# One edge loop, two orders: TensorE's sums, transposes and projections, and ScalarE's copies to match

### Which function is being tuned?

```python
ke = layer_norm(x_edge @ Wke); ve = layer_norm(x_edge @ Wve)          # per head
rel_k = layer_norm(concat([ke, k[:, src]], -1) @ relk_W + relk_b)
qk = sum(q[:, dst] * rel_k, -1) / 4.0
lse = log(segment_sum(exp(qk), dst))                                  # with the running maximum
rel_v = layer_norm(concat([ve, v[:, src]], -1) @ relv_W + relv_b)
agg = segment_sum((qk - lse[dst])[..., None] * rel_v, dst)
z = layer_norm(relu(agg @ z_W + z_b))
x = layernorm(x + z)
```

### Which lines change?

TensorE's list: the first half of the sums moves ahead of the transposes; the first projection (y, group c-1) and, ahead of it, the transpose of the scores at the end of a batch move to the end; and the second projection (u) first waits until TensorE's own matmuls that expand the queries of this turn have signalled. ScalarE's list: the squares come right behind the first Relu and belong to group c-2 now; the copy of the sums' first half comes ahead of the copy of the transposed features; the copy of the second half moves ahead of the exponential for y and the logarithm for z; the copy of the transposed scores goes behind them.

```diff
@@ -1134,6 +1134,7 @@
                     elif x == 1:
                         pe.wait_ge(s_oht, 1)
                     nc.tensor.matmul(misc, t["nfeat"][:], feat[:, kb, (x % BATCH) * GE:(x % BATCH + 1) * GE], start=True, stop=True).then_inc(s_ohtp, 1)
+                sums(c - 10, i, loop, 0)
                 if is_group(c, loop):
                     n, k = UNROLL * i + c, c % EA
                     pe.wait_ge(s_ea[k], 16 * use(c, i, EA) if loop or c < GROUPS - 1 else 16 * use(c, i, EA) + 16)
@@ -1144,25 +1145,6 @@
                     for j in range(TILES):
                         last = nc.tensor.transpose(eat_ps[:, j * P:(j + 1) * P], ea[:, k, j, :], ident[:])
                     last.then_inc(s_tr, 1)
-                sums(c - 10, i, loop, 0)
-                x = c - 1
-                if is_group(x, loop):
-                    n = UNROLL * i + x
-                    pe.wait_ge(s_eat, n + 1)
-                    if loop or x >= 1:
-                        pe.wait_ge(s_ysq, n)
-                    project(x, i, 0, y_ps, s_y)
-                x = c - 10
-                if is_batch_end(x, loop):
-                    n, ng = UNROLL * i + x, groups_in(x, loop)
-                    x0 = x - (ng - 1)
-                    pe.wait_ge(s_qk, n + 1)
-                    pe.wait_ge(s_eat, UNROLL * i + c + 1 if is_group(c, loop) else GROUPS)
-                    if loop or x >= BATCH:
-                        pe.wait_ge(s_qktc, batch(x, i))
-                    h0 = x0 % HR
-                    src = hh[:, h0:h0 + ng, :, :, 2 * C].rearrange("p g t h -> p (g t h)")
-                    nc.tensor.transpose(eat_ps[0:H * TILES * ng, 0:P], src, ident[:]).then_inc(s_qkt, 1)
                 x = c - 5
                 if is_group(x, loop):
                     n, k, kb = UNROLL * i + x, x % QR, (x // BATCH) % FB
@@ -1185,7 +1167,27 @@
                     n = UNROLL * i + x
                     if loop or x >= 1:
                         pe.wait_ge(s_p, n)
+                    if loop or 5 <= c < GROUPS + 5:
+                        pe.wait_ge(s_qx, UNROLL * i + c - 4)
                     project(x, i, 2 * HC, u_ps, s_u)
+                x = c - 10
+                if is_batch_end(x, loop):
+                    n, ng = UNROLL * i + x, groups_in(x, loop)
+                    x0 = x - (ng - 1)
+                    pe.wait_ge(s_qk, n + 1)
+                    pe.wait_ge(s_eat, UNROLL * i + c + 1 if is_group(c, loop) else GROUPS)
+                    if loop or x >= BATCH:
+                        pe.wait_ge(s_qktc, batch(x, i))
+                    h0 = x0 % HR
+                    src = hh[:, h0:h0 + ng, :, :, 2 * C].rearrange("p g t h -> p (g t h)")
+                    nc.tensor.transpose(eat_ps[0:H * TILES * ng, 0:P], src, ident[:]).then_inc(s_qkt, 1)
+                x = c - 1
+                if is_group(x, loop):
+                    n = UNROLL * i + x
+                    pe.wait_ge(s_eat, n + 1)
+                    if loop or x >= 1:
+                        pe.wait_ge(s_ysq, n)
+                    project(x, i, 0, y_ps, s_y)
             every(pe, body, GROUPS + 10)
 
         @block.scalar
@@ -1207,13 +1209,20 @@
                     if loop or x >= 2:
                         act.wait_ge(s_qx, n - 1)
                     nc.scalar.activation(oht[:, x % 2, :], misc, ACT.Relu).then_inc(s_oht, 1)
+                x = c - 2
+                if is_group(x, loop):
+                    n = UNROLL * i + x
+                    act.wait_ge(s_y, n + 1)
+                    if loop or x >= 2:
+                        act.wait_ge(s_yv, n - 1)
+                    nc.scalar.activation(ysq[:, x % 2, :, :].rearrange("p (b t) c -> p b (t c)", b=2), y_ps, ACT.Square).then_inc(s_ysq, 1)
+                copy_sums(c - 10, i, loop, 0)
                 if is_group(c, loop):
                     n = UNROLL * i + c
                     act.wait_ge(s_tr, n + 1)
                     if loop or c >= 4:
                         act.wait_ge(s_u, n - 3)
                     nc.scalar.activation(eat[:, c % 4, :], eat_ps, ACT.Copy).then_inc(s_eat, 1)
-                copy_sums(c - 10, i, loop, 0)
                 x = c - 5
                 if is_group(x, loop):
                     n, k = UNROLL * i + x, x % PR
@@ -1221,13 +1230,6 @@
                     if loop or x >= ZR:
                         act.wait_ge(s_z, n - ZR + 1)
                     nc.scalar.activation(z[:, x % ZR, :, 0:2 * H, 0:C], p[:, k, :, :, :, 0:C].rearrange("p t h k c -> p t (h k) c"), ACT.Square).then_inc(s_psq, 1)
-                x = c - 1
-                if is_group(x, loop):
-                    n = UNROLL * i + x
-                    act.wait_ge(s_y, n + 1)
-                    if loop or x >= 2:
-                        act.wait_ge(s_yv, n - 1)
-                    nc.scalar.activation(ysq[:, x % 2, :, :].rearrange("p (b t) c -> p b (t c)", b=2), y_ps, ACT.Square).then_inc(s_ysq, 1)
                 x = c - 3
                 if is_group(x, loop):
                     n = UNROLL * i + x
@@ -1242,6 +1244,21 @@
                     if loop or x >= OR:
                         act.wait_ge(s_agg, 2 * (n - OR) + 2)
                     nc.scalar.activation(oh[:, x % OR, :, :].rearrange("p j n -> p (j n)"), misc, ACT.Relu).then_inc(s_oh, 1)
+                copy_sums(c - 10, i, loop, 1)
+                x = c - 3
+                if is_group(x, loop):
+                    n = UNROLL * i + x
+                    act.wait_ge(s_yl, n + 1)
+                    if loop or x >= 2:
+                        act.wait_ge(s_p, n - 1)
+                    nc.scalar.activation(yr[:, x % 2, :, :], yln[:], ACT.Exp, scale=-0.5).then_inc(s_yr, 1)
+                x = c - 7
+                if is_group(x, loop):
+                    n = UNROLL * i + x
+                    act.wait_ge(s_z, n + 1)
+                    if loop or x >= 1:
+                        act.wait_ge(s_zw, n)
+                    nc.scalar.activation(zln[:], zs[:, x % WR, :, 0:2 * H], ACT.Ln, bias=t["eps_c"][:, 0:1], scale=1.0 / D).then_inc(s_zl, 1)
                 x = c - 10
                 if is_batch_end(x, loop):
                     b, kb, ng = batch(x, i), (x // BATCH) % 2, groups_in(x, loop)
@@ -1249,21 +1266,6 @@
                     if loop or x // BATCH >= 2:
                         act.wait_ge(s_qst[kb], 16 * (2 * i + (x // BATCH) // 2))
                     nc.scalar.activation(qkt[0:H * TILES * ng, kb, :], eat_ps[0:H * TILES * ng, 0:P], ACT.Copy).then_inc(s_qktc, 1)
-                x = c - 3
-                if is_group(x, loop):
-                    n = UNROLL * i + x
-                    act.wait_ge(s_yl, n + 1)
-                    if loop or x >= 2:
-                        act.wait_ge(s_p, n - 1)
-                    nc.scalar.activation(yr[:, x % 2, :, :], yln[:], ACT.Exp, scale=-0.5).then_inc(s_yr, 1)
-                x = c - 7
-                if is_group(x, loop):
-                    n = UNROLL * i + x
-                    act.wait_ge(s_z, n + 1)
-                    if loop or x >= 1:
-                        act.wait_ge(s_zw, n)
-                    nc.scalar.activation(zln[:], zs[:, x % WR, :, 0:2 * H], ACT.Ln, bias=t["eps_c"][:, 0:1], scale=1.0 / D).then_inc(s_zl, 1)
-                copy_sums(c - 10, i, loop, 1)
                 x = c - 7
                 if is_group(x, loop):
                     n = UNROLL * i + x
```

More of the change, by code:

```diff
@@ L1265, in body @@
                     nc.scalar.activation(zln[:], zs[:, x % WR, :, 0:2 * H], ACT.Ln, bias=t["eps_c"][:, 0:1], scale=1.0 / D).then_inc(s_zl, 1)
-                copy_sums(c - 10, i, loop, 1)
+                x = c - 10
+                if is_batch_end(x, loop):
+                    b, kb, ng = batch(x, i), (x // BATCH) % 2, groups_in(x, loop)
+                    act.wait_ge(s_qkt, b + 1)
+                    if loop or x // BATCH >= 2:
+                        act.wait_ge(s_qst[kb], 16 * (2 * i + (x // BATCH) // 2))
+                    nc.scalar.activation(qkt[0:H * TILES * ng, kb, :], eat_ps[0:H * TILES * ng, 0:P], ACT.Copy).then_inc(s_qktc, 1)
                 x = c - 7
```

### What did one profiled run look like?

One profiled execution on the slowest core, in us unless ns is written; L12 is line 12 of the kernel. 1 busy time (PEld: TensorE's weight loads), 2 busy tenths in 40 slices (PEclk: granted clock), 3 DMA queues, 4 the chain that ended last, 5 costly groups with the idle time before them and its releaser, 6 DMA issues. The chain is left out here.

```text
span 3155.8 us, 76074 instructions
## 1 busy us (share of the span) xinstructions
PE 2886.3 (91%) x18870; PEld 2534.1 (80%) x18870; DVE 2924.6 (93%) x3387; ACT 2300.8 (73%) x5276; POOL 2438.3 (77%) x2622
## 2 busy tenths in 40 slices
PE   4558999999999999999999999999999999996935
PEld 3326989899898999999888888889899999884723
DVE  5667999999999999999999999999999999996837
ACT  1335778888888888888788888788888888884516
POOL 7366888888888888888888888888888888883761
PEclk9778999999999999999999999999999999998957
DMA  3256888888888888888888888888888888886532
GB/s 72 74 153 191 252 245 252 255 253 254 253 254 253 254 251 254 256 256 252 250 249 251 250 252 251 252 250 248 259 249 254 255 255 255 253 251 202 145 89 66
DMA packets 660921, 715.95 MB, mean 227 GB/s; under 512 B 97993, under 2 KB 554430, under 8 KB 660469
## 3 DMA queue, kind: packets, MB, share of 16 engines
q1 hardware_dynamic: 568201, 499.33, 50.3%
q0 software_dynamic: 84896, 211.42, 26.0%
q10 hardware_dynamic: 7756, 4.43, 0.6%
HBM read 482.62 MB, written 231.46 MB: 226 GB/s over the span
## 5 line engine op out<-in xcount | busy, mean ns | idle before, releaser
L1301 POOL DMA_INDIRECT e_rows<-node_table,e_gcol x1564 | 1962.3, 1255 | 436.4 <-issue 421.6
L1123 PE MATMUL banks<-w_edge,e_eat 128*128 128x240 f32 x6256 | 1398.7, 367 | 3.8 <-DVE e_p L1399 3.1
L1123 PEld LDWEIGHTS banks<-w_edge,e_eat 128*128 128x128 f32 x6256 | 1190.2, 190 | 93.5 <-DVE e_p L1399 3.4
L1116 PE MATMUL banks<-e_h,e_oh 128*128 128x248 f32 x3128 | 820.4, 385 | 20.6 <-ACT e_agg L1200 11.1
L1200 ACT ACTIVATE e_agg<-banks 128x496 f32<-128x496 f32 x782 | 456.7, 584 | 415.1 <-PE banks L1116 332.8
L1411 DVE TENSOR_REDUCE e_zs<-e_z 128x96 f32<-128x1440 f32 x391 | 641.9, 1642 | 0.2
L1116 PEld LDWEIGHTS banks<-e_h,e_oh 128*128 128x128 f32 x3128 | 532.8, 190 | 70.7 <-issue 16.7
L1399 DVE TENSOR_TENSOR e_p<-banks,e_yr 128x960 f32<-128x960 f32 x391 | 449.7, 1150 | 16.1 <-issue 7.4
L1379 DVE TENSOR_TENSOR e_p<-e_p,e_rows 128x960 f32<-128x960 f32 x391 | 449.8, 1150 | 0.0
L1416 DVE TENSOR_TENSOR e_h<-e_p,e_zw 128x960 f32<-128x960 f32 x391 | 448.6, 1147 | 1.2 <-POOL e_zw L1314 1.2
L1426 DVE TENSOR_REDUCE e_yvar<-e_ysq 128x64 f32<-128x960 f32 x391 | 447.4, 1144 | 0.0
(11 more groups left out here) (413 smaller groups left out, 2678.0 us busy)
## 6 DMA issues: line engine op xcount, KB each, us to landing
tile_sums<-e_agg SPq DMA_DIRECT2D x391, 496.0 KB
e_q<-q_by_rank SPq DMA_DIRECT2D x1564, 96.0 KB
e_ea<-in_edge_attr SPq DMA_DIRECT2D x390, 256.0 KB
e_rows<-node_table,e_gcol POOLq DMA_INDIRECT x1564
edge_lse<-t_lse_sb SPq DMA_DIRECT2D x14, 448.0 KB
edge_qk<-e_qkt SPq DMA_DIRECT2D x130, 48.0 KB
node_table<-n_tb SPq DMA_DIRECT2D x24, 240.0 KB
n_x<-in_x SPq DMA_DIRECT2D x24, 128.0 KB
```

Source lines behind the costliest of these rows:

```text
L1116: last = nc.tensor.matmul(agg_ps[:, (j % 2) * AW:(j % 2 + 1) * AW], oh[:, x % OR, j, :], hh[:, x % HR, j, :, :].rearrange("p h e -> p (h e ...
L1123: last = nc.tensor.matmul(out_ps[:, j // 2, (j % 2) * 2 * HC:(j % 2 + 1) * 2 * HC], eat[:, x % 4, j * P:(j + 1) * P], t["w_edge"][:, at:at ...
L1301: g.indirect_dma_start(out=rows[:, k, j, :], out_offset=None, in_=table, in_offset=bass.IndirectOffsetOnAxis(ap=gcol[:, kb, at:at + 1].bit ...
```

### What were the times without the change?

| what | before |
|---|---|
| median of 3 runs | 3144.72 us (3141.08 to 3164.45) |
| profiled execution: its time, its span | 3157.64 us, 3155.8 us |
| TensorE matmul busy | 2886.3 us, 91% |
| VectorE busy | 2924.6 us, 93% |
| ScalarE busy | 2300.8 us, 73% |
| GpSimd busy | 2438.3 us, 77% |
| ScalarE's copy of the sums (L1200), mean of one | 584 ns, 782 of them |
| ScalarE idle just before that copy | 415.1 us, of which 332.8 put down to the sums' matmuls (L1116) |
| mean granted TensorE clock | 0.962 |

### What happened to the run time?

Change in run time: +17.5%.

| what | before | after |
|---|---|---|
| median of 10 runs | 3160.68 us (3141.08 to 3183.71) | 3715.17 us (3693.73 to 3738.24) |
| ratio, 95% interval | | 1.175 (1.170 to 1.180) |
| profiled span | 3155.8 us | 3735.4 us |
| TensorE matmul busy | 2886.3 us, 91% | 3036.4 us, 81% |
| VectorE busy | 2924.6 us, 93% | 2957.9 us, 79% |

What follows compares the result with a forecast made beforehand. The prediction took TensorE and VectorE as both full in the loop, and added a TensorE wait of 0.14 us times 391 groups, 55 us, to the kernel before, giving 3200 us, range 3120 to 3280.

Steps and rivals of the forecast that it cites:

- the side: Whole kernel: slower by over 1%, chance 0.60; within 1% had 0.32, faster by over 1% had 0.08.
- the cause that I gave: TensorE between the sums' halves: waits about 0.2 us per group for ScalarE's first-half copy, 55 us in all.
- the wait on its own queries is free, since the second half's matmuls lie between: TensorE ahead of the second projection: waiting for its query matmuls' signal costs nothing, covered by the sums' second half.
- The term that I had reckoned with: Sums' second half: ScalarE's copy done after 2.40 us, TensorE there after 2.38; with signal and weight load, 0.14 us times 391.
- the change has hardly a source of gain: Full TensorE and VectorE lose no instruction; idle time could return some 8 us over the loop, perhaps 15 more elsewhere.

### Why the prediction fell short

The measured time is 3715 us, 17.5% over the 3161 us of before. I had predicted 3200 us, with a range of 3120 to 3280: the side was right, the size was not, and the cause that I gave is not the one, so that the side came out was luck.

**The main cause is the added wait of TensorE for the signal of its own query matmuls, because that signal comes up to 3.5 us after they end (at 95%).** In the trace of the changed kernel it is 2.17 us behind their recorded end in the median (0.01, 2.2 and 3.4 us in turns), and in the turns with a late signal TensorE does nothing from the end of the sums until it comes. From the start of u to the end of the next query matmuls TensorE needs 5.78 us without a pause (u is the second projection); with a signal 2.30 us late and 0.06 us to start, u came 8.14 us after the last u in the turn that I followed; the mean turn is 8.12 us instead of 6.59, which over 391 groups makes 598 us, against 555 measured. The wait alone, put into the kernel before, took it to 3538 us from 3226 on that chip. The whole change without the wait took 3386 us there. With the wait put on the signal of the second code's matmuls, just ahead of the queries', for which TensorE does not have to wait, it took 3421 us.

**The step that failed: "the wait on its own queries is free, since the second half's matmuls lie between".** I took a release to need about 0.12 us, as behind the projection in one row that I had read, and 1.1 us of sums to cover it. That holds for a signal on time: with GpSimd's gathers left out, the signal was 0.01 us behind the matmuls in every turn that I can read, and the changed kernel, wait included, took 3145 us; TensorE was idle 2.4 us ahead of its projections in the whole kernel. With the gathers in, the signal of the queries was 2.2 us late already before the change; TensorE did not wait for it, and the engines that did lost little by it. The page of before did show it in one row: ScalarE's copy of the sums idle for 415.1 us, 332.8 of them put down to the sums' matmuls. I read that as ScalarE having spare time. In the turn that I look at now, the copy started 1.37 us behind the sums' recorded end, after ScalarE had been idle for 1.00 us; I didn't ask why.

**The new order has a cost of its own, also by the late signals.** Without the wait the change is still 4.9% over before (3386 us, 1.037 to 1.061 of it). In ScalarE's list the copy of the second half of the sums now stands ahead of the exponential and the logarithm that VectorE and GpSimd wait for. ScalarE's idle time ahead of its copies of the sums rose from 415.1 to 639.0 us, and that of VectorE ahead of the product that reads the exponential from 16.1 to 191.0. That late signals are behind it is shown by leaving the gathers out, which takes nearly all of the change's cost away; the path through the exponential is read from the trace and was not tried by itself.

**The term that I had reckoned with, TensorE waiting for ScalarE's copy between the two halves of the sums, was 55 us in my sum.** It is not what the trace of the changed kernel shows: ahead of the sums TensorE's matmuls are idle for 9.4 us in all (20.6 before), 3.9 of them ahead of the second halves, and their weight loads for 108.8 (70.7 before). It does come up once the added wait is taken out: there the matmuls are idle for 155.6 us ahead of the sums, 60.1 of them ahead of the second halves, but behind copies that ScalarE makes late. With no late signals, by leaving the gathers out of both kernels, all of the change together, wait and orders, costs 3145 - 3120 = 25 us (one run each, on two chips), or (6.60 - 6.52) x 391 = 31 us by the turns in their traces, about half of what I gave this one term; which part of the change that is, no run shows.

**That the change has hardly a source of gain held.** VectorE was already busy for 498.66 of 500 us, and with the gathers in no form of the change that was timed beat the kernel before. But I had put all that could be won by any means at about 23 us, and on one chip the kernel before took 3226 us with the gathers and 3120 without them (one run each), so about 106 us hung on the gathers in the old order, too. Where they lie is open: the turns in the middle of the loop, 6.59 us with the gathers and 6.52 without, give only 27 us, from traces of two chips.

**What delays the signal is narrowed down, not settled.** It is not the bytes: with the same bytes brought in by plain loads that SyncE issues (252 GB/s, as before) all signals were on time, and the changed kernel took 3156 us. So it is GpSimd's gathers themselves, the way they are issued, or the gathers' scattered rows, since the plain loads read consecutive ones. Which of these, and through what part of the chip, no run here tells.

### What carries over to other kernels?

Before an engine is made to wait for its own or another's matmuls, read in the trace how long after their recorded end others that wait for the same signal really start; here four queues that started within 0.1 us of each other, 2.3 us after the matmul, showed a late signal and not four busy engines. A row such as "idle 415 us, released by a matmul" on an engine with spare time is worth a look at one turn of the timeline. A late signal costs little as long as everyone who waits for it has work until it comes, so order lists such that the wait stands as far behind its matmul as it can, and let no full engine wait for it.

### What did the runs show of the hardware?

With GpSimd issuing gathers, the semaphore update of a TensorE matmul came up to 4.85 us (95%, the change with the wait on the codes) behind the matmul's recorded end; without them, in three kernels, 0.01 us at 5%, in the median and at 95%. The Trainium skill ("Perfetto Trace Analysis", section "Tensor Engine Instruction (MATMUL, LD_WEIGHTS)") says that the profiler reckons a matmul's end from its size, and that the update is pushed only once PSUM has acknowledged the writes. The traces agree that the two are different events, 0.01 us apart without gathers and 2.2 us with them; whether it is the acknowledgement that is late, no run here shows.

When a signal is late depends on where it falls in GpSimd's row of gathers. In the five kernels with gathers, from 700 to 2500 us, the signal of the query matmuls was more than 0.3 us late in all of 463 turns in which they ended within 0.25 us after the start of a gather, and in all of 469 in which they ended 0.9 to 1.35 us after the start of a short one (under 1.2 us), that is, near its end. Where they ended 0.9 us or more after the start of a long one (over 1.5 us), it was late in 14 of 102. So a shift of a few tenths of a microsecond between two engines that hand each other nothing directly decides over 2 us. That may be why the same wait cost 9.7% in the old order and 11 to 13 points in the new one; it was not tried by itself. A late signal holds up the ones behind it: in before, the sums' update followed the queries' by about 0.06 us.
